# Three graph layers on one core: every 128-row tile gathered by POOL, the row-by-row fetches of SyncE and ScalarE taken out

## The edit

The class `Fetch` with its two users (SyncE and ScalarE), the offset lists `ids` that VectorE computed for it, the extra tiles, their semaphores and every wait on them are taken out. POOL gathers all 8 tiles of every group, and ScalarE's one activation over the second half of a layer 0 group always has 4 tiles.

```diff
-FETCHES = 3
-EIGHT = 8
-LOAD = 16
...
-        third = sb("third", [P, 2, P])
-        extra = {"SP": [spare_float[:, 2 * P:3 * P], spare_float[:, 3 * P:4 * P],
-                        third[:, 0, :]],
...
-                if not sorted_edges:
-                    nc.vector.tensor_scalar(ids[0][0:ROWS, c, :], e_src[:, GROUP - P:GROUP],
-                                            float(ROW_BYTES), None, ALU.mult)
...
             full = (st.n - st.u + RING * (1 + st.late)) * (16 * HALF // RING)
-            if st.late or h == 0:
-                return full
-            return full - 16 * sum(n <= st.n and n % RING == st.u
-                                   for a in (by_sync, by_act) for n in a.uses)
+            return full
...
                     nc.scalar.wait_ge(sems.scaled, st.n * 2 + (h + 1))
-                    own = h and other is not None
-                    if own:
-                        nc.scalar.activation(other.tile(m), other.tile(m), ACT.Relu)
-                    v = rows[:, st.u, h * HALF:(h + 1) * HALF - own, :]
+                    v = rows[:, st.u, h * HALF:(h + 1) * HALF, :]
...
                     nc.scalar.wait_ge(sems.rows[st.u][h], gathered(st, h))
-                    if h and other is not None:
-                        other.wait(nc.scalar, m)
                     nc.scalar.sem_inc(sems.ready, 1)
...
-            other, _ = fetched_by(layer, Block(g, FIRST[layer], n, RING))
-            for t in range(TPG - (other is not None)):
+            for t in range(TPG):
                 nc.gpsimd.indirect_dma_start(
                     rows[:, u, t, :], None, table,
...
-        class Fetch:
...
-                for j in range(EIGHT):
-                    row = part * EIGHT + j
-                    at = self.at[n % 2][half * EIGHT + j]
-                    eng.dma_start(self.tile(m)[row:row + 1, :].bitcast(BYTE),
-                                  table[bass.ds(at, ROW_BYTES)].rearrange("(p n) -> p n", p=1)
-                                  ).then_inc(s_fetched[self.name][m % FETCHES], 16)
...
-        by_sync = Fetch("SP", (9, 1, 1), (16, 24, 24), 0)
-        by_act = Fetch("ACT", (9, 1, 1), (8, 16, 16), 1)
...
                     tile = rows[:, st.u, t, :]
-                    if other is not None and t == TPG - 1:
-                        tile = other.tile(m)
                     ins = nc.tensor.matmul(ps_edge[k][:, 0:P], tile,
...
-                        linked(v.tensor_scalar(held_int[0:r, 0:P], word[:, GROUP - P:GROUP],
-                                               P.bit_length() - 1, ROW_BYTES.bit_length() - 1,
-                                               ALU.logical_shift_right,
-                                               ALU.logical_shift_left))
-                        linked(v.tensor_scalar(ids[1][0:r, c, :], held_int[0:r, 0:P],
-                                               -float(ROW_BYTES), 0.0, ALU.add, ALU.max))
...
-            for k in range(by_sync.rates[0] // EIGHT):
-                by_sync.eight(eng, 0, step, k)
...
-                eights = by_act.rates[layer] // EIGHT
-                for k in range(q * eights // PAIR, (q + 1) * eights // PAIR):
-                    by_act.eight(eng, layer, step, k)
...
-                    if layer and eng is nc.sync:
-                        eights = by_sync.rates[layer] // EIGHT
-                        for k in range(q * eights // PAIR, (q + 1) * eights // PAIR):
-                            by_sync.eight(eng, layer, s, k)
```

More of the change, by code:

```diff
@@ L36 @@
 LAG_TRIM = 2
-FETCHES = 3
-EIGHT = 8
-LOAD = 16
-ROW_BYTES = 4 * P
-BYTE = mybir.dt.uint8
 MOST = 80
@@ L209, in build @@
         own_row = place[:, GROUPS:, :].rearrange("p g t -> p (g t)")
[L210 to L213, removed]
-        third = sb("third", [P, 2, P])
-        extra = {"SP": [spare_float[:, 2 * P:3 * P], spare_float[:, 3 * P:4 * P],
-                        third[:, 0, :]],
-                 "ACT": [spare_int[:, 4 * P:5 * P].bitcast(F32),
-                         spare_int[:, 5 * P:6 * P].bitcast(F32), third[:, 1, :]]}
         low = sb("low", [ROWS, CHUNKS])
@@ L327, in build @@
         edge_main = EdgeSems("e")
-        s_fetched = {"SP": ring_sems("s_fetched_sp", FETCHES),
-                     "ACT": ring_sems("s_fetched_act", FETCHES)}
         s_turned = sem("s_turned")
@@ L669, in act_ready @@
         def act_ready(layer, sems, st):
-            other, m = fetched_by(layer, st)
             nc.scalar.wait_ge(sems.hot, st.n + 1)
@@ L866, in dve_group @@
                         tile = rows[:, st.u, t, :]
-                        if other is not None and t == TPG - 1:
-                            other.wait(nc.vector, m)
-                            tile = other.tile(m)
                         ins = nc.vector.scalar_tensor_tensor(
```

## The program it belongs to

```python
def _L0_gnn_ref(node_feats, edge_feats, src, dst, W_msg, b_msg, W_out, b_out):
    edge_in = node_feats[src] * edge_feats[:, None]
    msg = relu(edge_in @ W_msg + b_msg)
    agg = segment_sum(msg, dst, num_segments=N)
    return relu(agg @ W_out + b_out)

def _rgcn_layer(x, W, SW, b, src, dst, rel):
    xt = einsum('nd,rde->rne', x, W)
    msg = xt[rel, src]
    agg = segment_sum(msg, dst, num_segments=N)
    return relu(agg + x @ SW + b)

x = layernorm(x + _L0_gnn_ref(x, edge_weight, src, dst, ...))
x = layernorm(x + two _rgcn_layer calls (w1, sl1, b1), (w2, sl2, b2) on x)
```

## Baseline

| | |
|---|---|
| time, median of 3 runs | 6006.23 us (6003.33 to 6008.38) |
| time of the profiled execution | 6001.11 us |
| its span | 5998.9 us |
| granted TensorE clock, mean | 0.619 |
| busy: PE | 2942.0 us (49%) |
| busy: PE weight load | 2284.5 us (38%) |
| busy: DVE | 2713.4 us (45%) |
| busy: ACT | 606.8 us (10%) |
| busy: POOL | 4484.7 us (75%) |
| chain that ended last | POOL 46%, issue 15%, DMA 2%, PE 2% |
| DMA queue of the POOL gathers | 151808 packets, 311.21 MB, 20.1% of 16 engines |
| DMA queue of SyncE and ScalarE | 121732 packets, 152.61 MB, 7.4% of 16 engines |

### One profiled run, no edit

How to read it: one execution, slowest core, us unless ns; L and a number is a source line. 1 busy time by engine, 2 the same in 40 slices (tenths; PEclk the granted TensorE clock), 3 DMA queues, 4 the chain that set the end, 5 groups by cost and what they waited for, 6 DMA issues and landing times.

```text
span 5998.9 us, 63932 instructions
## 1 busy us (share of the span) xinstructions
PE 2942.0 (49%) x11892; PEld 2284.5 (38%) x11892; DVE 2713.4 (45%) x5898; ACT 606.8 (10%) x1350; POOL 4484.7 (75%) x4763
## 2 busy tenths in 40 slices
PE   6344444445555545555555555554444444444444
PEld 5333333334433433333343343333333333333333
DVE  6988888888666623333333333332222222222221
ACT  3121222222221100000000000000000000000000
POOL 7777777777777677777777777777777777777776
PEclk9666666667666656666666666665555555555555
DMA  6233333333233322222222222222222222222222
GB/s 184 62 93 89 89 87 87 89 89 93 85 89 89 84 69 82 82 79 82 82 79 82 82 79 82 82 77 62 61 61 61 61 61 61 61 61 61 61 61 56
DMA packets 282021, 470.20 MB, mean 78 GB/s; under 512 B 110524, under 2 KB 172644, under 8 KB 281604
## 3 DMA queue, kind: packets, MB, share of 16 engines
q0 software_dynamic: 151808, 311.21, 20.1%
q1 hardware_dynamic: 121732, 152.61, 7.4%
q10 hardware_dynamic: 8064, 2.18, 0.2%
HBM read 343.56 MB, written 122.05 MB: 78 GB/s over the span
## 4 chain that ended last, share of the span: by engine, by line
POOL 46%; issue 15%; DMA 2%; PE 2%; DVE 0%; ACTq 0%; POOLq 0%; ACT 0%; SPq 0%; DVEq 0%
POOL rows L713 46%; DMA rows<-rel_table,rel_index 2%; PE bank L896 2%; PE bank L1136 0%; DMA rel_table<-tab 0%; ACTq L830 0%; POOLq L617 0%; DMA rows<-msg_table,msg_index 0%; DVE picked L1175 0%; PE bank L1150 0%; DVE onehot L848 0%; ACT tab L1075 0%; DVE tab L1196 0%; DMA kind_of<-kind_line 0%; DVE place L1186 0%
## 5 line engine op out<-in xcount | busy, mean ns | idle before, releaser
L713 POOL DMA_INDIRECT rows<-rel_table,rel_index x3096 | 2921.0, 943 | 989.2 <-issue 922.2
L896 PE MATMUL bank<-onehot,rows 128*128 128x128 f32 x9488 | 2055.4, 391 | 2425.3 <-ACTq L686 1542.6
L896 PEld LDWEIGHTS bank<-onehot,rows 128*128 128x128 f32 x9488 | 1835.4, 290 | 2738.3 <-ACTq L686 1721.8
L713 POOL DMA_INDIRECT rows<-msg_table,msg_index x1584 | 1496.5, 945 | 489.8 <-issue 478.7
L883 DVE TENSOR_TENSOR agg<-agg,bank 128x128 f32 x602 | 170.9, 284 | 1656.1 <-PE bank L896 1652.6
L848 DVE TENSOR_TENSOR onehot<-bank,place 128x1024 f32<-128x1024 f32 x602 | 728.2, 1210 | 9.8 <-ACT agg L1061 3.8
L1136 PE MATMUL bank<-wr,feat 128*128 128x512 f32 x784 | 599.4, 909 | 227.4 <-ACT feat L1095 226.3
L870 DVE SCALAR_TENSOR_TENSOR rows<-rows,weight,bank 128x128 f32<-128x128 f32 x1584 | 429.9, 341 | 169.7 <-DMA rows<-msg_table,msg_index 169.5
L1175 DVE TENSOR_TENSOR picked<-bank,chosen 128x512 f32<-128x512 f32 x392 | 268.7, 691 | 450.8 <-ACT tab L1075 443.8
L1196 DVE COPY tab<-bank 128x512 f32<-128x512 f32 x196 | 135.4, 691 | 602.4 <-PE bank L1136 601.3
L681 ACT ACTIVATE rows<-rows 128x512 f32<-128x512 f32 (+1 forms) x416 | 259.2, 625 | 1282.3 <-DVE rows L870 1280.2
(11 more groups left out here) (139 smaller groups left out, 1373.9 us busy)
## 6 DMA issues: line engine op xcount, KB each, us to landing
rel_table<-tab SPq DMA_DIRECT2D x196, 512.0 KB, 2.9
rows<-rel_table,rel_index POOLq DMA_INDIRECT x3096
weight<-rel_table SPq DMA_DIRECT2D x2816, 0.5 KB
rel_index<-rel_table ACTq DMA_DIRECT2D x1792, 0.5 KB
rows<-msg_table,msg_index POOLq DMA_INDIRECT x1584
third<-rel_table SPq DMA_DIRECT2D x1536, 0.5 KB
weight<-msg_table SPq DMA_DIRECT2D x1024, 0.5 KB
third<-rel_table ACTq DMA_DIRECT2D x1024, 0.5 KB
```

Of the source, the lines that this page charges most:

```text
L713: nc.gpsimd.indirect_dma_start(rows[:, u, t, :], None, table, bass.IndirectOffsetOnAxis(ap=table_index[:, g, t:t + 1], axis=0)).then_inc(e ...
L896: ins = nc.tensor.matmul(ps_edge[k][:, 0:P], tile, onehot[:, k, t, :], start=t == 0, stop=t == TPG - 1)
```

## Timing with the edit

Change in run time: +1.5%.

| | before | after |
|---|---|---|
| time, median of 6 runs | 6003.66 us (6001.75 to 6008.38) | 6094.74 us (6093.57 to 6095.16) |
| time of the profiled execution | 6001.11 us | 6096.47 us |
| its span | 5998.9 us | 6094.6 us |
| instructions | 63932 | 44958 |
| granted TensorE clock, mean | 0.619 | 0.614 |

The kernel is slower by 91.1 us; the ratio is 1.015, with a 95% interval of 1.0137 to 1.0163. It runs 18,974 instructions fewer and takes longer. POOL's queue has 2304 packets more, 32 for each of 72 gathers.

A forecast was written before the change was run, and what follows sets the result against it. The prediction took POOL, issuing gathers without a break, to bound all three layers. 72 more gathers at 1.248 us add 90 us to the time before, all else nothing, giving 6096 us, range 6087 to 6104 us.

The forecast's parts named there:

- POOL bounds the kernel in all three layers.: Whole kernel: POOL issues one gather after another from about 10 us to 5987 us, each keeping it busy 943 to 945 ns.
- 72 tiles, each at 1.248 us, so +90 us.: POOL's gathers: the 72 tiles fetched row by row come back at POOL's pitch, 72 x 1.248 = +90 us.
- The fetches' own work is off the chain.: SyncE, ScalarE, VectorE: removed row DMAs, register loads, offset lists and waits on extra tiles lie off POOL's chain; no gain.
- The pitch doesn't depend on the row DMAs.: POOL's gathers: same pitch with DMA engines 20% busy, ahead of the first fetch, as at 31%, within a gather's rounding.
- The 84 waits named after TensorE are mostly the usual gap.: POOL's 32.4 us of waits on TensorE: one real wait of 7.1 us, the other 83 gaps of the usual 0.3 us.
- The waits for the tables stay.: POOL between layers: the 45.7 us of waits for the last table stores stay, coming after a layer's last gather.
- The way to the other side: Rival: removal returns POOL's table and TensorE waits (45.7 + 32.4 us), some 5 ns per gap; near 5993 us; faster: 0.01.

## Afterwards

### Why the prediction was right

The measured cause, outright: POOL issues one gather after another from 10 us to 12 us before the end, with only two stops of over 10 us, one between each pair of layers, at a pitch of 1.248 us that nothing in the change alters, and the change gives it 72 gathers more. With those 72 gathers alone put into the kernel before, all row fetches still running, it took 6095.78 us, against 6094.74 us for the change and 6004.30 us for the kernel before beside it.

- **"POOL bounds the kernel in all three layers."** It held. A kernel without the 72 gathers and without the row fetches took 6003.12 us, the same as before; one in which 27 of the tiles went back to POOL took 6037.18 us, where 27 x 1.248 us on top of 6004.30 gives 6038. The time follows the number of POOL's gathers and, but for some 20 us when 594 of them moved half the rows, nothing else that was varied. The granted TensorE clock was not varied. Its mean was 0.61 to 0.62 in the traces kept, and POOL's pitch was the same at 0.66 (1538 gathers in 1920 us of the second layer) and at 0.50 (1534 in 1915 us of the third). But one execution of the kernel before had a mean clock of 0.516 and took 6034.99 us, and what bounded that one is open.
- **72 tiles, each at 1.248 us, so +90 us.** The measured difference was 91.1 us, and the trace after has exactly 4816 gathers against 4744. The forecast of 6096 us was 1.3 us above the median of 6094.74, and that it came so close is in part luck, as two small errors offset each other: it stood on a median of before of 6006.23 us from three runs, which came out 2.6 us lower over six (6003.66), and its difference was 1.2 us too small.
- **The fetches' own work is off the chain.** It held, and is the step that the profile alone couldn't prove. SyncE and ScalarE issued 9216 one-row DMAs, and taking them away without giving POOL more to do changed the time by 1.2 us of 6004, which is noise (the ratio's interval is 0.9983 to 1.0006). VectorE's offset lists stayed in that kernel; they too were still there in the one with the 72 gathers put in, which ended 1.0 us from the changed one.
- **The pitch doesn't depend on the row DMAs.** It held: 1000 us in the middle of the run hold 802 gathers before and 802 after the change. In two further kernels the same stretch held 800 with the row DMAs and 801 without them, so the 2 ns a gather by which executions differ don't go with the row DMAs.
- **The 84 waits named after TensorE are mostly the usual gap.** It held. Their number was 84 with 72 groups of seven gathers, 88 with the same 72 and no fetch, 62 with 45 such groups, and 11 and 15 with none, and the time rose where their total fell. Whoever had taken the 32.4 us of that line for stalls that a slower POOL would absorb would have forecast some 25 us too little.
- **"The waits for the tables stay."** Nearly: 45.7 us before and 49.9 us after in the profiled executions. The prediction put this term at nothing, and it is 4.2 us of the 95.7 us between those two executions. It was 43.7 to 48.6 us in the four other kernels, in no order with what they changed, so it is taken as variation of the run; what moves it was not tried.
- **The way to the other side** (signals and stores that the fetches had delayed, given back whole, and a shorter gap behind each gather, 5993 us) had no part in it: with the fetches in place and with them gone, kernels of equal POOL count agree within 1.2 us in their medians.

The prediction didn't say what the 1.248 us consist of. With 64 rows in place of 128 in 594 of the gathers the kernel took 6075.09 us, 33 ns less for each of them, of which 28 ns are POOL's own busy time. So from 64 to 128 rows nearly all of the pitch stays as it is. An estimate from that one difference, taken as linear, is 56 to 66 ns for the 128 rows and about 1.18 us for the rest. Whether the rest is a price of the instruction or of its 32 packets, which were as many with 64 rows, stays open. The Trainium skill says in "DMA: Bandwidth & Descriptors", section "Anatomy of one DMA — SWDGE (gpsimd) path", that descriptor generation there is small and that many descriptors can be emitted before their added cost shows; by that rule, halving a gather's rows should hardly move the time, and the 28 to 33 ns of 1248 agree. That a gather is cheap for POOL doesn't follow: with 64 rows it still kept POOL busy for 0.90 us.

The Trainium skill, in "GPSIMD Engine Reference", section "Key points", calls GpSimd the only option for indirect and gather DMAs. The indirect DMAs of this case were all POOL's, so no run here tests that for the instruction, but it isn't so for the work: before the change 72 tiles of gathered rows came in by plain DMAs of SyncE and ScalarE whose offsets lay in registers, 128 DMAs a tile, and each such tile took some 1.25 us off the kernel's end (91.1 us for 72). Where the two differ, the measurement decides.

### What to carry to other kernels

When one engine issues without a break, price a change by how many of its instructions come or go, times the pitch from start to start (here 0.944 us busy plus a gap of 0.304 us), not by busy time alone (72 x 0.944 us would have said 68 us for the measured 91) or by how much work the other engines lose. Clumsy work on idle queues (9216 DMAs of 512 bytes) was worth keeping here for taking 1.5% of the gathers off that engine. Before a line of waits goes into a sum, divide it by its count and look at its longest: 83 waits of 0.3 us, next to a gap of 0.3 us that is always there, are not stalls, and only the one of 7.1 us is.

### What was not expected of the hardware

An indirect gather kept POOL busy for 0.90 us in place of 0.94 us when its rows were halved from 128 to 64, and the whole kernel became 33 ns shorter for each; between these two sizes the number of gathers counts, and their size hardly does. The queue counted 32 packets a gather at either size. The one-row DMAs from the other two engines, 24 + 16 rows in some 20 us in the second layer, left the gathers' pitch at 1.25 us, with the DMA engines busy for 28% of the stretch from 3000 to 4000 us with them and for 27% without.
